# A graph attention layer on one core: the last ten columns' dots, the statistics, the block loads and the order of the last windows

### What does this kernel compute?

```python
h = jnp.maximum(_layernorm(x, axis=-1), 0.0)
z = h @ W.T
z_src, z_dst = z[src], z[dst]
a_src, a_dst, a_e = (A[0, :F_OUT], A[0, F_OUT:2 * F_OUT], A[0, 2 * F_OUT:])
logits = z_src @ a_src + z_dst @ a_dst + e_feat @ a_e
e = jax.nn.leaky_relu(logits, ALPHA)
m = jax.ops.segment_max(e, dst, num_segments=N)
ex = jnp.exp(e - m[dst])
denom = jax.ops.segment_sum(ex, dst, num_segments=N)
alpha = ex / denom[dst]
out = x + jax.ops.segment_sum(alpha[:, None] * z_src, dst, num_segments=N)
```

### What was edited?

For the last ten columns VectorE alone makes s, and their store is split into two of five columns. ScalarE copies `uv_bc` and VectorE `WT`, the latter behind the statistics of block 1. ScalarE keeps TensorE's dots of a block within the next block, no longer ahead of it. The loads of the edge blocks wait until the table is out. In the last windows the edge terms of the last block move behind `den` (one step later), the step before the last takes the order of `last`, `again` starts with a part of the sums, exp goes ahead of `aggT`, and the last two windows' weights read `iota` from SBUF in place of PSUM.

```diff
@@ -128,7 +128,7 @@
         assert (UNROLL - 1) * G >= TN
         wide_set = sem("wide_set")
         table_out = sem("table_out")
-        late_d = [NT * k + j for k in range(NS) for j in (*range(ON_POOL), *range(ON_POOL + ON_PE, NT))]
+        late_d = [NT * k + j for k in range(NS) for j in range(NT) if k == NS - 1 or not ON_POOL <= j < ON_POOL + ON_PE]
 
         with ExitStack() as ctx:
             x_all = sb("x_all", [PN, TN, F], F32, ctx)
@@ -249,14 +249,10 @@
                             for p, n in ((0, FRONT_P), (FRONT_P, PN - FRONT_P)):
                                 sp.dma_start(x_all[p:p + n, t:t + GRP, :], x_tiles[p:p + n, t:t + GRP, :]).then_inc(done, 16)
 
-                    def store(k):
-
-                        sp.wait_ge(s_kept, k + 1)
-                        sp.wait_ge(dots_made, ON_DVE * (k + 1))
-                        sp.wait_ge(pool_dots, k + 1)
+                    def store(t, upto):
+
                         for p, n in ((0, FRONT_P), (FRONT_P, PN - FRONT_P)):
-                            sp.dma_start(table_tiles[p:p + n, NT * k:NT * k + NT, :],
-                                         hs[p:p + n, NT * k:NT * k + NT, :]).then_inc(table_out, 16)
+                            sp.dma_start(table_tiles[p:p + n, t:upto, :], hs[p:p + n, t:upto, :]).then_inc(table_out, 16)
 
                     load(0)
                     sp.wait_ge(line_set, 1)
@@ -285,8 +281,14 @@
                     sp.wait_ge(pads_out, 32)
                     sp.wait_ge(line16_made, 1)
                     sp.dma_start(line_of(dst16_pad[CH:CH + E]), line16[:]).then_inc(line16_out, 16)
-                    for k in range(NS):
-                        store(k)
+                    for k in range(NS - 1):
+                        sp.wait_ge(s_kept, k + 1)
+                        sp.wait_ge(dots_made, ON_DVE * (k + 1))
+                        sp.wait_ge(pool_dots, k + 1)
+                        store(NT * k, NT * k + NT)
+                    for j in (GRP, NT):
+                        sp.wait_ge(dots_made, ON_DVE * (NS - 1) + j)
+                        store(NT * (NS - 1) + j - GRP, NT * (NS - 1) + j)
                     sp.wait_ge(line16_out, 16)
 
                 @block.gpsimd
@@ -336,7 +338,7 @@
                     cast(0)
                     dots(1)
                     cast(1)
-                    for k in range(2, NS):
+                    for k in range(2, NS - 1):
                         dots(k)
 
                 @block.tensor
@@ -411,7 +413,8 @@
                         if k == 4:
                             pe.wait_ge(src_kept, 1)
                             turn_rows(0, 1, turned_rows[0])
-                        one(Step(k))
+                        if k + 1 < NS:
+                            one(Step(k))
                     pe.wait_ge(bads, 3)
                     nc.tensor.transpose(bad_ps, bad[:, TESTS:TESTS + 1], ident[0:CH, 0:CH]).then_inc(bad_turned, 1)
 
@@ -438,23 +441,27 @@
                         nc.scalar.copy(hT[:, q].rearrange("p t f n -> p (t f n)"),
                                        turn_ps[:, q, 0:2 * KF * PN]).then_inc(hT_kept, 1)
 
+                    def keep_dots(k):
+
+                        wait(act, dots_done, k.times(1, 1))
+                        nc.scalar.copy(hs[:, NT * k.c + ON_POOL:NT * k.c + ON_POOL + ON_PE, S], dots_ps[:, :, 0]).then_inc(s_kept, 1)
+                        nc.scalar.copy(d_all[:, bass.ds(k.times(NT, ON_POOL), ON_PE)], dots_ps[:, :, 1]).then_inc(dots_free, 1)
+
                     def one(k):
 
                         for j in range(2, NT):
                             relu(k, j)
-                            if j in (ON_POOL + 3, ON_POOL + 5):
+                            if j in (ON_POOL + 3, ON_POOL + 5) and k.c + 1 < NS:
                                 move(k, (j - ON_POOL - 3) // 2)
-                            if j == 3 and k.c == 0:
+                            if j == 4 and k.c:
+                                keep_dots(k.plus(-1))
+                            if j == 7 and k.c == 0:
                                 root(k.plus(1))
                         if k.c + 2 < NS:
                             root(k.plus(2))
                         if k.c + 1 < NS:
                             relu(k.plus(1), 0)
                             relu(k.plus(1), 1)
-                        wait(act, dots_done, k.times(1, 1))
-                        nc.scalar.copy(hs[:, NT * k.c + ON_POOL:NT * k.c + ON_POOL + ON_PE, S], dots_ps[:, :, 0]).then_inc(s_kept, 1)
-                        nc.scalar.copy(d_all[:, bass.ds(k.times(NT, ON_POOL), ON_PE)], dots_ps[:, :, 1]).then_inc(dots_free, 1)
-
                     act.wait_ge(ones_made, 1)
                     nc.scalar.activation(warm[:], ones[:, 0:1], ACT.Sqrt).then_inc(warmed, 1)
                     act.wait_ge(weights_in, 48)
@@ -464,8 +471,9 @@
                     act.wait_ge(hs_set, 1)
                     relu(Step(0), 0)
                     relu(Step(0), 1)
-                    act.wait_ge(wt_turned, 1)
-                    nc.scalar.copy(WT[:].rearrange("p a f -> p (a f)"), wt_ps[:]).then_inc(wt_kept, 1)
+                    act.wait_ge(uv_bc_summed, 1)
+                    nc.scalar.copy(uv_bc[:].rearrange("p s f -> p (s f)"),
+                                   uv_bc_ps[0:PN].rearrange("p s f -> p (s f)")).then_inc(uv_bc_kept, 1)
                     act.sem_inc(dots_free, 1)
 
                     def keep_src(q):
@@ -487,12 +495,12 @@
                 def _(dve):
                     def dot(k, j):
 
-                        first = ON_PE + ON_POOL
-                        wait(dve, h_made, k.times(NT, first + j + 1))
-                        if ON_DVE * k.c + j >= 2:
-                            wait(dve, dots_made, k.times(ON_DVE, j - 1))
-                        t = NT * k.c + first + j
-                        nc.vector.tensor_tensor_reduce(junk[:, (ON_DVE * k.c + j) % 2, :], hs[:, t, 0:F], uv_bc_ps[0:PN, 0, :],
+                        m = ON_DVE * k + j
+                        t = NT * k + (j if k + 1 == NS else ON_PE + ON_POOL + j)
+                        dve.wait_ge(h_made, t + 1)
+                        if m >= 2:
+                            dve.wait_ge(dots_made, m - 1)
+                        nc.vector.tensor_tensor_reduce(junk[:, m % 2, :], hs[:, t, 0:F], uv_bc_ps[0:PN, 0, :],
                                                        1.0, 0.0, ALU.mult, ALU.add, hs[:, t, S:S + 1]).then_inc(dots_made, 1)
 
                     def edges():
@@ -586,20 +594,20 @@
                     roots(Step(0))
                     dve.wait_ge(uv_summed, 1)
                     nc.vector.tensor_copy(uv_col[:].rearrange("p f s -> p (f s)"), uv_ps).then_inc(uv_kept, 1)
-                    dve.wait_ge(uv_bc_summed, 1)
-                    nc.vector.tensor_copy(uv_bc[:], uv_bc_ps[0:PN]).then_inc(uv_bc_kept, 1)
                     spread(Step(1))
+                    dve.wait_ge(wt_turned, 1)
+                    nc.vector.tensor_copy(WT[:].rearrange("p a f -> p (a f)"), wt_ps[:]).then_inc(wt_kept, 1)
                     roots(Step(1))
                     for k in range(NS):
-                        if k + 1 == NS:
+                        if k + 2 < NS:
+                            spread(Step(k + 2))
+                        for j in range(NT if k + 1 == NS else ON_DVE):
+                            dot(k, j)
+                        if k + 2 == NS:
                             edges()
                         if k + 2 < NS:
-                            spread(Step(k + 2))
-                        for j in range(ON_DVE):
-                            dot(Step(k), j)
-                        if k + 2 < NS:
                             roots(Step(k + 2))
-                    dve.wait_ge(dots_free, NS + 1)
+                    dve.wait_ge(dots_free, NS)
                     dve.wait_ge(d3_set, 1)
                     dve.wait_ge(bad_turned, 1)
                     nc.vector.tensor_reduce(bad_row[:, 0:1], bad_ps, AX.X, ALU.max).then_inc(bads, 1)
@@ -866,6 +874,7 @@
                             sp.dma_start(out[bass.ds(w.times(WN, p), n), :], o[p:p + n, h]).then_inc(stored[h], 16)
 
                 def body():
+                    sp.wait_ge(table_out, 32 * (NS + 1))
                     load(Step(0))
                     load(Step(1))
                     sp.wait_ge(d_made, len(late_d))
@@ -896,7 +905,7 @@
 
                 def body():
                     pool.sem_inc(slot_free, 1)
-                    pool.wait_ge(table_out, 32 * NS)
+                    pool.wait_ge(table_out, 32 * (NS + 1))
                     steps(pool, one)
 
                 if_sorted(pool, body)
@@ -985,23 +994,25 @@
                     turn_top(k)
                     outer(k.plus(-2))
                     sums(w, 3)
+                    if has(k, 1, NB):
+                        targets(k.plus(1))
                     sums(w, 4)
 
                 def again(k):
 
                     w = k.plus(-1)
```

(30 more changed lines are left out.)

### Where does the old version spend its time?

One profiled execution on the slowest core, in us unless ns is written; L12 is line 12 of the kernel. 1 busy time (PEld: TensorE's weight loads), 2 busy tenths in 40 slices (PEclk: granted clock), 3 DMA queues, 4 the chain that ended last, 5 costly groups with the idle time before them and its releaser, 6 DMA issues.

```text
span 1137.5 us, 16818 instructions
## 1 busy us (share of the span) xinstructions
PE 883.1 (78%) x4833; PEld 708.4 (62%) x4833; DVE 798.8 (70%) x2521; ACT 484.1 (43%) x721; POOL 821.5 (72%) x895
## 2 busy tenths in 40 slices
PE   4713788788788888788787788788788888888776
PEld 3712566676666666667676676576666666666555
DVE  6754677776776776776785786786776776775674
ACT  3844443443443443443443443443543543533410
POOL 5657777777777777777777777777777777777760
PEclk8556889998998889989999998998999899889879
DMA  9785556656656656657557557557557557557540
GB/s 230 242 230 150 151 156 175 184 157 181 176 155 180 179 154 185 174 158 188 166 160 194 158 161 198 155 159 199 155 158 200 156 158 198 156 158 199 153 112 27
DMA packets 174492, 193.01 MB, mean 170 GB/s; under 512 B 124183, under 2 KB 139602, under 8 KB 173841
## 3 DMA queue, kind: packets, MB, share of 16 engines
q0 software_dynamic: 39888, 109.82, 35.5%
q1 hardware_dynamic: 133634, 82.58, 26.0%
q10 hardware_dynamic: 944, 0.30, 0.1%
HBM read 179.55 MB, written 13.09 MB: 169 GB/s over the span
## 4 chain that ended last, share of the span: by engine, by line
POOL 66%; issue 22%; PE 4%; DMA 3%; DVE 2%; SPq 1%; ACT 1%; POOLq 0%; ACTq 0%; DVEq 0%
POOL gathered_rows L894 66%; PE acc L936 2%; DVE wts L1142 1%; DMA x_all<-in_x 1%; PE dots_ps L383 1%; DMA ae_bc<-in_A 1%; SPq L273 1%; DMA node_table<-gathered_rows 1%; PE turn_ps L370 1%; ACT gathered_rows L432 0%; DMA gathered_rows<-node_table,index 0%; SPq L250 0%; PE z_ps L973 0%; DVE ef_a L1121 0%; DVE stats L543 0%
## 5 line engine op out<-in xcount | busy, mean ns | idle before, releaser
L894 POOL DMA_INDIRECT gathered_rows<-node_table,index x831 | 786.9, 947 | 261.6 <-issue 252.9
L936 PE MATMUL acc<-gathered_rows,wts 128*128 128x257 f32 x2758 | 730.4, 422 | 133.4 <-DVE wts L1142 120.8
L936 PEld LDWEIGHTS acc<-gathered_rows,wts 128*128 128x128 f32 x2758 | 570.2, 213 | 248.1 <-DVE wts L1142 135.0
L1142 DVE TENSOR_SCALAR wts<-held_ps,rel,ex 128x128 f32<-128x128 f32 x1379 | 444.0, 398 | 16.4 <-ACT ex L1088 15.9
L1062 ACT ACTIVATE apart<-dst_bc,id_now 128x2176 bf16<-128x2176 int16 x147 | 184.2, 1315 | 13.2 <-DMA dst_wide<-in_dst 9.1
L1067 ACT ACTIVATE is_dst<-apart,one_col 128x2176 bf16<-128x2176 bf16 x147 | 184.2, 1315 | 2.1
L1088 ACT ACTIVATE ex<-below 128x17 f32<-128x17 f32 x50 | 10.9, 218 | 320.1 <-DVE below L1199 305.5
L1077 ACT ACTIVATE agg<-acc,den 128x256 f32<-128x256 f32 x49 | 23.2, 474 | 248.4 <-DVE den L1152 248.4
L1172 DVE TENSOR_TENSOR r<-gathered_rows,ee 128x17 f32<-128x17 f32 (+2 forms) x50 | 9.2, 185 | 158.5 <-DMA gathered_rows<-node_table,index 158.4
L1183 DVE TENSOR_TENSOR_SCAN fwd<-cut,turn_bank 17x191 f32<-17x191 f32 x50 | 27.0, 540 | 62.1 <-PE turn_bank L951 62.0
L1121 DVE TENSOR_TENSOR ef_a<-ef,held_ps 128x1088 f32<-128x1088 f32 x49 | 62.0, 1265 | 0.0
(11 more groups left out here) (121 smaller groups left out, 440.3 us busy)
## 6 DMA issues: line engine op xcount, KB each, us to landing
dst_bc<-dst_pad SPq DMA_DIRECT2D x49, 544.0 KB
ef<-in_edge_attr SPq DMA_DIRECT2D x48, 544.0 KB
gathered_rows<-node_table,index POOLq DMA_INDIRECT x831, 2.7
x_now<-in_x SPq DMA_DIRECT2D x48, 128.0 KB, 4.9
out<-o SPq DMA_DIRECT2D x48, 128.0 KB
node_table<-gathered_rows SPq DMA_DIRECT2D x5, 1128.8 KB
x_all<-in_x SPq DMA_DIRECT2D x10, 560.0 KB
dst_wide<-in_dst SPq DMA_DIRECT2D x47, 17.0 KB
```

Of the source, the lines that this page charges most:

```text
L894: pool.indirect_dma_start(out=rows[:, s, j, :], **on_row(table, index[:, s, j:j + 1])).then_inc(done, 16)
L936: mm = nc.tensor.matmul(acc[:, w.c % 2, 0:F + 1], wts[:, n, :], rows[0:CH, chunk // G % UNROLL, chunk % G, 0:F + 1], start=(n == first), s ...
L1142: ins = nc.vector.tensor_scalar(wts[:, n, :], iota_ps[:, at:at + WN], rel[:, h, b:b + 1], ex[:, h, b:b + 1], ALU.is_equal, ALU.mult)
```

### How long did it take before?

| what | value |
|---|---|
| time, median of 3 runs | 1136.94 us (1135.99 to 1139.27) |
| the profiled execution | 1139.27 us, span 1137.5 us |
| TensorE matmuls, busy | 883.1 us (78%) |
| GpSimd, busy | 821.5 us (72%) |
| VectorE, busy | 798.8 us (70%) |
| ScalarE, busy | 484.1 us (43%) |
| granted TensorE clock, mean | 0.874 |
| gathers on GpSimd (L894) | 831, 947 ns each; 261.6 us idle before them, of which 252.9 us issue |
| the chain that ended last | GpSimd 66%, issue 22%, TensorE 4%, DMA 3%, VectorE 2% |

### Faster or slower?

Run time went down by 0.59%.

The kernel takes 1130.06 us (median of 4 runs, 1129.86 to 1131.06); the kernel before, run beside it, 1136.7 (1135.99 to 1139.27). The ratio is 0.9941, 95% interval 0.9927 to 0.9955: 6.7 us of 1137 faster.

What follows compares the result with a forecast made beforehand. GpSimd's gathers were taken to set the pace between table and tail, so only head and tail could give time: 2.7 + 4 + 1 + 1 = 8.7 us, so 1128.3 us, range 1124.0 to 1133.0.

Steps and rivals of the forecast that it cites:

- The middle passes the head's gain on: Between table and tail: GpSimd sets the pace with 831 gathers, one every 1.25 us; nothing later swallows the head's gain.
- The head: Up to the first gather at 66.73: the halved last table store lands 2 to 3 us sooner; estimate 2.7 us.
- this store would leave no sooner: Last table store: VectorE's edge tests until 55.72 to 55.89, then ten dots at 0.34 us, end near 59.0.
- The step before the last block: Tail: den first restarts TensorE 3 us sooner, and the logits' turn no longer waits behind sums and product; 4 us.
- two parts of the sums: Step before the last block: two more parts and the output product were said to stand ahead of the logits' turn.
- The last step: End of the tail: exp, no longer behind aggT, comes 2 us sooner, but the output product moves behind it; 1 us.
- Weights with ids from SBUF: Tail: weights read from SBUF in place of PSUM give perhaps 1 us, with no row to price it.
- The way to slower that was named: Head and last block: dots 0.56 us apart, late store and loads, turn behind sums costing 2 to 4 us; 1141 us.

### Why was the prediction right in direction and range, and too high in the tail?

The kernel was forecast at 1128.3 us (1124 to 1133), as 8.7 us of gain; it takes 1130.06, a gain of 6.7 (ratio 0.9941).

**The main cause: two stretches that GpSimd does not cover became shorter, and they add.** The head of the change alone, with the last windows of before, gains 3.0 us (1134.18 us); the last windows alone, on the head of before, 3.6 us (1133.53 us). Their sum of 6.6 is the whole, as far as these times can tell (some 1.7 us). The 831 gathers between are as they were, 948 ns each with 0.30 us of issue.

**The middle passes the head's gain on: right.** GpSimd gathers without a wait once it has begun, so a first gather that comes sooner moves all that follows. The head alone shows it in the medians.

**The head, forecast at 2.7 us: right in size and nearly right in its steps.** In the six profiles with the new head the first gather came at 62.8 to 65.0 us, mean 63.9, for 66.7 in the two with the old one: 2.8 us. Most of that is the last store: half as long and with no block loads beside it, it was followed by the first gather after 5.5 to 6.2 us in place of 7.7. Which of the two gave more was not tried. The prediction held that this store would leave no sooner, as VectorE still had its edge tests until 55.9 and ten dots behind them; it left 0.2 to 1.8 us sooner, as the tests ended at 53.5 to 55.1. The step missed that the tests stand behind dots of the block before, which wait for ScalarE. From the last square root on ScalarE to the start of the tests it is 8.3 us in both profiles with the old head and 7.5 in all six with the new one; ScalarE's wait of 0.57 us for TensorE's dots is gone from this stretch. The other part, 0 to 1.6 us, was there before that square root and differs from execution to execution; the trace of the changed kernel, with 3.8 us at the first gather, has much of it.

**The step before the last block, forecast at 4 us: right in kind, somewhat high.** Here the turn of r (TensorE's transpose of the logits, which the scans and then exp wait for) was queued behind the turn of `agg`, which came late because VectorE made `den` (the sums that `agg` is divided by) only behind the edge terms of the last block. With both put back the kernel gains 3.3 us less (ratio 0.997, 1135.14 us), and exp comes 9.01 us behind r in place of 6.74. The prediction gave the credit to den coming first, with the order of TensorE as a help. The runs show two sufficient cures of one wait. With den late again but the turn of r kept ahead, the kernel lost 0.2 us; with the old order but den early, 0.3; neither can be told from nothing, and exp was 6.49 and 6.07 us behind r. The wait needed both: r's turn queued behind a part that needs `agg`, and `agg` late. Of the 5.8 us by which the turn moved, 2.9 arrived at exp, because TensorE's next sums, ten matmuls in 4.49 us at a mean granted clock of 0.55, came between the scan and the turn of its result; before, they had stood ahead of the turn of r. (The prediction counted two parts of the sums there; it was one, of these ten matmuls, besides the turn of agg and the output product.) The 3.3 us may hold up to 1.7 us of something else: in the profile with both put back, the granted clock fell to 0.77 in the last step of all, where it was 1.00 with one or none put back.

**The last step, forecast at 1 us: it came to nothing in the changed kernel.** Exp came 0.6 us sooner after r (5.64 us for 6.28), and den 0.6 us later after exp (5.63 for 5.02), as the output product moved into the last sums. The new order does bring exp forward: with the weights' ids (`iota`) read from PSUM again it came 4.83 us behind r. With them from SBUF r itself comes sooner, and its turn then waits for TensorE's sums. No run changes the order of this step alone. The lead at r of the last columns is 8.21 us in the traces, and 8.24 at the end.

**Weights with ids from SBUF, forecast at perhaps 1 us without a row: not shown.** Putting them back into PSUM costs 1.2 us (1131.46 us), but the intervals overlap, and the traces don't bear it out. 23 weights from PSUM take 7.43 us, a spacing of (7.43 - 0.40) / 22 = 0.32 us; the 19 from SBUF, 5.13 us, some 0.26 to 0.27. The Trainium skill, "VectorE: DVE Perf Modes", section "Why PSUM operands drop a tier", says that a PSUM operand caps fp32 work at the 1× mode, as the mode 2×_2P needs both SBUF read ports and PSUM has only one for VectorE. The trace agrees in direction with 0.32 and 0.26; at 128 elements that saves a fifth, not a half. But VectorE was not the limit: the scan of the next step then waited 2.08 us for TensorE in place of 0.80, and from exp of the step before the last block to the last exp it took 22.82 us with ids from SBUF and 22.73 from PSUM. Behind that exp the profile with ids from PSUM lost 1.9 us up to den, at a granted clock of 0.78 for 1.00; its seven weights account for 0.4.

So the whole overshoot is in the tail: 6 us forecast, 3.6 measured (2.3 to 5.0); in the traces it is 4.4, as from r of the step before the last block to the last output it takes 38.2 us in place of 42.6. The failed step was to add up what each wait costs as if nothing else stood behind it. VectorE's and ScalarE's savings met TensorE's sums, which took part of them back in three steps running. The two terms that the runs don't bear out, the last step and the weights, make 2 us of the 8.7, and the overshoot is 2.0; these times can't divide it further.

**The way to slower that was named happened only in one part.** It had ten dots 0.56 us apart, late loads, and a last turn held up by sums. But for the first two (0.55), the ten dots ran 0.34 us apart, as relu was ahead of them. Loads behind the table delayed nothing that the windows waited for: VectorE still waited 4.17 us for the first window's gathered rows (7.71 before). The last turn of r did come later, 2.06 us behind r for 0.21, but exp no longer stood behind the copy of `aggT` and came 0.6 us sooner after r all the same.

### What carries over to other kernels?

When an in-order engine has a short, urgent instruction behind one that waits for another engine, there are two cures: move the urgent one up, or make the other's input earlier. Try each alone; here either gave the whole within the noise, and the second added no more than 0.2 to 0.3 us of 3.3.

Price a tail by the next engine that becomes the limit, not by the sum of the waits seen: a wait of 6 us removed was worth 2.9 at the next exp. Compare the granted clock of the same stretch before a difference between two profiles is put down to an edit. And where one engine sets the pace of the middle, change what is before and behind it, and measure the two alone: they added here within the noise (6.6 us for 6.7).

### What did the runs show of the hardware?

The same gathers do not take the same time in each profiled execution. From the first to the last gather it was 1038.8 us in the profile of before and 1039.9 after; 1041.3 with the new head alone, 1041.5 with the new last windows alone, and 1041.3, 1038.5, 1039.9 and 1040.2 in four kernels that differ from the changed one only in the last windows. That is up to 3 us between executions, as much as each part of this change is worth: single profiles can't size it.

TensorE's granted clock can differ between executions in the same stretch. Six profiles have the same order of TensorE's work in the last step, where it waits 1.8 to 2.1 us for the first weights. In four of them the 18 matmuls up to den were then busy 4.2 us at a clock of 1.00, in two 5.85 us at a mean of 0.77 and 0.78, and den came 1.7 and 1.9 us later behind exp. What decides between them is open.

A gather took 0.95 us. Beside weights with ids from SBUF it took 0.94 to 1.05 in five profiles (0.97 to 1.02 in the changed kernel), beside weights with ids from PSUM at the same place 0.94 or 0.95 in three. The Trainium skill, "GPSIMD Engine Reference", section "Specifications", says that GpSimd's SBUF interfaces are shared with VectorE, with contention in VectorE's two-port modes; the trace of the changed kernel agrees with its three gathers of 0.97 to 1.02, though weakly: single gathers of 1.00 to 1.10 us stand elsewhere in these profiles too. In the last windows of the changed kernel this cost some 0.1 us; reading the ids from SBUF in all windows, where gathers set the pace, was not tried.
